# Counting one-hots by one half-precision compare for up to eight steps, in a three-layer graph network

## The chip, the cores and the metric

One core of one Trainium2 chip runs the whole kernel in one launch. The metric is the device time of one execution in microseconds (us). Times of before come from three executions and from one execution taken by the hardware profiler.

## What is computed

A graph of 12,500 nodes with 128 features and 200,000 edges, sorted by target node, goes through a layer norm and a ReLU, then through three graph convolutions, and the result is added to the input:

```python
def _sage_conv(x, src, dst, Wl, bl, Wr):
    agg = jax.ops.segment_sum(x[src], dst, num_segments=x.shape[0])
    deg = jax.ops.segment_sum(jnp.ones_like(dst, dtype=x.dtype), dst, num_segments=x.shape[0])
    mean = agg / jnp.maximum(deg, 1.0)[:, None]
    return mean @ Wl + bl + x @ Wr
...
h = jnp.maximum(_layernorm(x, axis=-1), 0.0)
h = relu(batchnorm(sage_conv(h)))   # 128 -> 256 features
h = relu(batchnorm(sage_conv(h)))   # 256 -> 256
x = x + sage_conv(h)                # 256 -> 128
```

## The kernel before

The edges are cut into 1563 tiles of 128. In each layer a **body** handles 20 tiles (16 in the last layer) in four **parts**. For a part GpSimd (POOL) issues five indirect DMAs (`gather`, L650), each of which fetches 128 source rows into one of 20 places of `ring` by the indices in `idx_now`. VectorE (DVE) makes a narrow one-hot of the 32 target places in reach of each tile (`hots`, through `one_hots`, L1167). TensorE (PE) multiplies rows and one-hot, ten weight loads and ten matmuls in the profile's rows for a part (`sum_part`, L876). DVE adds the five results to the sums (`accumulate`, L1192). ScalarE (ACT) stages the indices of a part for the next body as soon as PE has summed that part (L754), and POOL waits for them. So POOL can be up to four parts ahead of PE.

Layer 0 has 79 bodies. Beside its gathers it builds `edge_count`, a table by which layers 1 and 2 handle the low-numbered targets with dense matmuls in place of gathers. The table has 46 groups of 64 targets. It comes from 2208 **steps**. In a step, two one-hots stand against each other: `low_hot` (128 values, an edge's source modulo 128) and `code_hot` (392 values, four targets times 98 source blocks), both half precision. PE multiplies them (`count_edges`, L894), ACT writes the sums away (L767), and SP stores them once for 64 targets.

The order of the work is written by hand in `first_bodies`. Bodies 0 to 8 make the tables `low_all` and `code_all`, one value a step (`keep_codes`). Bodies 9 to 22 hold the first 544 steps, in parts of 6 to 32 steps. Bodies 23 to 46 hold 48 steps each, twelve a part. Bodies 47 to 62 hold 32 each, eight a part. Bodies 63 to 78 count degrees instead (`window_degrees`, L1214 to L1220). In a part, every engine goes through its own list: DVE makes the counting one-hots of the part, then adds the part's sums, then makes the narrow one-hots of the part for the next body; PE sums the part and then counts it.

`count_hots` (L1309 to L1323) has 16 slots for one-hots. It makes the low one-hots of up to 16 steps by one compare whose value is read as a 32-bit number with step 0 (L1167), and then each code one-hot by an instruction of its own with a per-partition scalar (L1321). It waits on `s_count_step` until PE has used the slots. PE waits in `count_edges` (L879 to L896) for all steps of a part if there are at most 16, and step by step otherwise.

Of the kernel before, what the change touches and what calls it, by code (L numbers as in the profile page):

```python
# [6 lines left out]
P = 128  # L7
# [11 lines left out]
STEPS = KCH * P  # L19
# [32 lines left out]
COUNTED_C = 6  # L52
COUNTED = COUNTED_C * P
SLOTS = 16
CODES = BLOCKS * GN
GROUPS_HB = HB // GN

# [3 lines left out]
SEGMENTS = ((0, 1, 4, 0), (1, 2, 2, 6), (2, 4, 2, 5), (4, 6, 2, 4), (6, 30, 1, 3), (30, 46, 1, 2))  # L61
assert sum(FIRST_CAPS) % SLOTS == 0 and all(GROUPS_HB * cap % SLOTS == 0 for *_, cap in SEGMENTS)

# [7 lines left out]
STEP_COLS = -(-COUNT_STEPS // 256) * 256  # L71
# [5 lines left out]
def gnn_kernel(nc, x, src, dst, Wl0, bl0, Wr0, g0, b0, Wl1, bl1, Wr1, g1, b1, Wl2, bl2, Wr2, out):  # L77
    f32 = mybir.dt.float32
    f16 = mybir.dt.float16
# [3 lines left out]
    ALU = mybir.AluOpType  # L83
    ACT = mybir.ActivationFunctionType
    ds = bass.ds

    ctx = ExitStack()
    with ctx:
        def sb(name, shape, dt=f32):
            return ctx.enter_context(nc.sbuf_tensor(name, shape, dt))  # L90

        def sem(name):
            return ctx.enter_context(nc.semaphore(name))
# [15 lines left out]
        area = sb("area", [P, PADDED])  # L109
# [14 lines left out]
        iota_row = sb("iota_row", [P, P])  # L124
        iota_code = sb("iota_code", [P, CODES], f16)
        part_col = sb("part_col", [P, 1])
# [58 lines left out]

        rel_f = area[:, 0:STEPS]
        window_loc, window_blk, window_i, window_blk_i = (area[:, STEPS + k * W * KCH:STEPS + (k + 1) * W * KCH] for k in range(4))
        low_all, code_all = (area[:, 2 * STEPS + k * STEP_COLS:2 * STEPS + (k + 1) * STEP_COLS] for k in range(2))
        bound_row, tile_row = (area[:, 2 * STEPS + k * STEP_COLS:2 * STEPS + (k + 1) * STEP_COLS] for k in range(2, 4))
        hot_at = 2 * STEPS + 2 * STEP_COLS  # L190
        low_hot = area[:, hot_at:hot_at + SLOTS * P // 2].bitcast(f16).rearrange("p (s n) -> p s n", n=P)
        code_hot = area[:, hot_at + SLOTS * P // 2:hot_at + SLOTS * (P + CODES) // 2].bitcast(f16).rearrange("p (s n) -> p s n", n=CODES)
        assert hot_at + SLOTS * (P + CODES) // 2 <= PADDED

        at_place = area[:, hot_at:hot_at + SLOTS * (P + CODES) // 2].bitcast(f16)
        degree_hot = [at_place[:, k * KCH * (P + BLOCKS):(k + 1) * KCH * (P + BLOCKS)].rearrange("p (c n) -> p c n", n=P + BLOCKS)
                      for k in range(2)]
        here = at_place[:, 2 * KCH * (P + BLOCKS):2 * KCH * (P + BLOCKS) + STEPS]
        assert 2 * KCH * (P + BLOCKS) + STEPS <= SLOTS * (P + CODES)
        h0T_stage = area[:, 2 * STEPS:2 * STEPS + DEPTH * CH].rearrange("p (u c) -> p u c", c=CH)  # L200
# [11 lines left out]
        ps = ctx.enter_context(nc.psum_tensor("ps", [P, 8, 512], f32))  # L212
# [72 lines left out]
        s_count_hot = sem("s_count_hot")  # L285
# [72 lines left out]
        def group(g):  # L358
            turns = CHUNKS // DEPTH
            return g * turns // GROUPS * DEPTH, CHUNKS if g == GROUPS - 1 else (g + 1) * turns // GROUPS * DEPTH  # L360
# [254 lines left out]
        def _(pool):  # L615
# [12 lines left out]
            pool.memset(ones_half[:, :], 1.0).then_inc(s_const, 1)  # L628
            pool.iota(iota_code[:, :], [[1, CODES]], base=0, channel_multiplier=0, **f).then_inc(s_const, 1)

# [214 lines left out]
        def _(pe):  # L845
# [33 lines left out]

            def count_edges(groups, step, hb, half, caps):  # L880
                n = sum(caps[k] for k in groups)
                if n <= SLOTS:
                    pe.wait_ge(s_count_hot, step + n)
                at = 0 if not isinstance(step, int) else step
                slot = sum(caps[:groups[0]])
                for k in groups:
                    if not (isinstance(hb, int) and hb == 0 and k < 4):

                        pe.wait_ge(s_count_ev, hb * GROUPS_HB + (k - 3))
                    for c in range(caps[k]):  # L890
                        if n > SLOTS:
                            pe.wait_ge(s_count_hot, at + 1)
                            at += 1
                        nc.tensor.matmul(ps[:, 4 + k % 4, 0:CODES], low_hot[:, slot % SLOTS, :], code_hot[:, slot % SLOTS, :],  # L894
                                         start=(c == 0), stop=(c == caps[k] - 1)).then_inc(s_count_step, 1)
                        slot += 1  # L896
# [31 lines left out]
            def body_0(i, counting):  # L928
# [3 lines left out]
                if isinstance(i, int):  # L932
# [4 lines left out]
                    if i == TABLE_BODIES - 1:  # L937
                        pe.wait_ge(s_insides, 1)
                        nc.tensor.matmul(ps[:, 3, 0:1], ones[:, :], tally[:, 7:8], start=True, stop=True).then_inc(s_total, 1)
            first_bodies(pe, body_0, count_edges, sum_degrees)  # L940

            def sum_late(layer):
# [142 lines left out]
        def _(dve):  # L1085
            V = nc.vector
            done = {s_dve: 0, s_sort: 0}

            def link(ins, s=s_dve):
                done[s] += 1  # L1090
                ins.then_inc(s, 1)
                dve.wait_ge(s, done[s])
# [65 lines left out]
            for g in range(GROUPS):  # L1158
                first, end = group(g)
# [4 lines left out]
            def one_hots(out, numbers, values):  # L1164

                n, w = values.shape[1], numbers.shape[1]
                return V.tensor_tensor(out, numbers.rearrange("p (a w) -> p a w", a=1).to_broadcast([P, n, w]),  # L1167
                                       values.rearrange("p (n a) -> p n a", a=1).to_broadcast([P, n, w]), ALU.is_equal)
# [126 lines left out]
            def keep_codes(j):  # L1295
                at, n = STEP_CHUNKS[j]
                dve.wait_ge(s_picked, j + 1)
                rel, ok = picked_rel[:, 0:n], picked_in[:, 0:n]
                V.tensor_copy(low_all[:, at:at + n], ps[:, 5, 0:n])
                link(V.tensor_tensor(rel, ps[:, 3, 0:n], bound_row[:, at:at + n], ALU.subtract))  # L1300
                link(V.tensor_scalar(ok, rel, 0.0, None, ALU.is_ge))
                link(V.scalar_tensor_tensor(out=ok, in0=rel, scalar=float(GN), in1=ok, op0=ALU.is_lt, op1=ALU.mult))
                V.reduce_sum(tally[:, 2 + j:3 + j], ok, mybir.AxisListType.X)
                link(V.tensor_tensor(rel, ps[:, 4, 0:n], rel, ALU.add))
                dve.sem_inc(s_codes, 1)
                link(V.scalar_tensor_tensor(out=rel, in0=rel, scalar=1.0, in1=ok, op0=ALU.add, op1=ALU.mult))
                link(V.tensor_scalar(code_all[:, at:at + n], rel, 1.0, None, ALU.subtract))

            def count_hots(groups, step, hb, half, caps):  # L1309
                n = sum(caps[k] for k in groups)  # L1310
                slot = sum(caps[:groups[0]])
                done = 0
                while done < n:
                    at = (slot + done) % SLOTS
                    count = min(n - done, SLOTS - at)
                    if not isinstance(step, int) or step + done + count > SLOTS:

                        dve.wait_ge(s_count_step, step + (done + count - SLOTS))
                    one_hots(low_hot[:, at:at + count, :], iota_code[:, 0:P], low_all[:, ds(step + done, count)])
                    for c in range(count):  # L1320
                        V.tensor_scalar(code_hot[:, at + c, :], iota_code[:, :], code_all[:, ds(step + (done + c), 1)], None,  # L1321
                                        ALU.is_equal).then_inc(s_count_hot, 1)
                    done += count  # L1323

            def body_0(i, counting):
# [26 lines left out]
            for u in range(DEPTH):  # L1352

                dve.wait_ge(s_h0T_out[u], 16 * uses(CHUNKS, u, DEPTH))
            first_bodies(dve, body_0, count_hots, window_degrees)
            dve.wait_ge(s_acc[0], BODIES[0] * PER_BODY[0])

# [179 lines left out]
```

## Time and profile before

| | |
|---|---|
| three executions | 5080.62, 5089.15, 5098.46 us (median 5089.15) |
| profiled execution | 5089.54 us, of it 5087.7 us in the span |
| mean granted TensorE clock | 0.767 of full speed |
| busy in the span | PE 3720.6 us, DVE 2314.3, ACT 697.4, POOL 3573.8 |
| counting of steps (first to last compare) | 370 to 1900 us of the span |

Busy time is the time in which an engine had an instruction in work; waits, register work and DMA issue by a queue don't count. A row of grouped instructions gives, behind the bar, the busy time in us and the mean duration of one in ns (durations of neighbours overlap a little on DVE), and then the idle time just before them with what ended it. A row of the timeline begins with start and duration in us.

### The profile page before, as it was taken

What the parts mean: (1) busy time and instruction counts of PE and PEld (TensorE: products, weight loads), DVE (VectorE), ACT (ScalarE), POOL (GpSimd) and SP (SyncE); (2) the same over time, 40 slices, a digit from 0 to 9 for tenths busy, and PEclk for the clock granted to TensorE, in tenths of its full rate; (3) what the DMA queues carried; (4) which work ended last, traced back from release to release, by engine and by line L of the source; (5) the groups of instructions that cost most, each with busy time, mean ns of one, the idle gap of its engine ahead of it and who ended that gap; (6) DMA issues with size and microseconds to landing.
All of it is one profiled execution on the core that took longest, in us unless ns stands there. A gap on an engine that the chain in (4) does not pass through costs nothing.

```text
span 5087.7 us, 70057 instructions
## 1 busy us (share of the span) xinstructions
PE 3720.6 (73%) x16512; PEld 2527.7 (50%) x16512; DVE 2314.3 (45%) x7909; ACT 697.4 (14%) x1817; POOL 3573.8 (70%) x3567
## 2 busy tenths in 40 slices
PE   2446766666666654447899999999988688888776
PEld 1234444444444444446766666666658344444446
DVE  4447767877876667776422222222226122222222
ACT  3001112232233330002300000000002000000002
POOL 2777777777777777772277777777773677777774
PEclk6566666676666565557999999999989788888887
DMA  6112234444444443113667777677766988888886
GB/s 174 47 51 73 97 100 157 162 147 147 163 157 172 175 163 110 48 48 68 227 196 203 204 208 205 200 205 202 203 208 197 245 218 214 216 214 220 207 222 199
DMA packets 781606, 848.84 MB, mean 167 GB/s; under 512 B 69895, under 2 KB 676505, under 8 KB 774394
## 3 DMA queue, kind: packets, MB, share of 16 engines
q1 hardware_dynamic: 654570, 560.41, 36.4%
q0 software_dynamic: 123712, 285.69, 20.0%
q10 hardware_dynamic: 3152, 1.06, 0.1%
q14 instruction: 138, 1.13, 0.1%
q8 instruction: 34, 0.56, 0.0%
HBM read 634.91 MB, written 211.98 MB: 166 GB/s over the span
## 4 chain that ended last, share of the span: by engine, by line
PE 41%; issue 19%; DVE 14%; POOL 11%; DMA 9%; DVEq 4%; SPq 1%; ACT 0%; POOLq 0%; ACTq 0%
PE ps L876 14%; PE ps L1007 13%; POOL ring L650 10%; PE ps L894 6%; DMA ring<-table,idx_now 6%; DVE area L1321 6%; DVE big L1192 2%; PE ps L1034 2%; PE ps L1049 2%; DVEq L1195 1%; DVE area L1167 1%; DVE wrong L1217 1%; DVE area L1220 1%; DVEq L1321 1%; PE ps L902 1%
## 5 line engine op out<-in xcount | busy, mean ns | idle before, releaser
L650 POOL DMA_INDIRECT ring<-table,idx_now x3376 | 3419.6, 1013 | 1175.5 <-issue 1083.1
L876 PEld LDWEIGHTS ps<-onehot,ring 128*128 128x128 f32 x8712 | 1309.8, 230 | 900.3 <-issue 833.3
L876 PE MATMUL ps<-onehot,ring 128*128 128x32 f32 x8712 | 1296.3, 305 | 624.7 <-issue 300.5
L1192 DVE TENSOR_TENSOR big<-big,ps 128x32 f32 (+1 forms) x3376 | 668.0, 198 | 2324.7 <-PE ps L876 1919.6
L1007 PE MATMUL ps<-area 128*128 128x512 f32 (+1 forms) x2744 | 1374.8, 646 | 24.2 <-DMA area<-table 23.3
L894 PE MATMUL ps<-area 128*128 128x392 f16 x2208 | 688.7, 491 | 323.1 <-DVE area L1321 322.7
L1007 PEld LDWEIGHTS ps<-area 128*128 128x128 f32 x2744 | 552.8, 214 | 562.1 <-issue 538.4
L894 PEld LDWEIGHTS ps<-area 128*128 128x128 f16 x2208 | 287.6, 138 | 619.8 <-issue 546.6
L754 ACT ACTIVATE idx_now<-idx_all 128x5 int32 (+3 forms) x716 | 147.5, 207 | 3247.9 <-PE ps L876 3236.6
L1321 DVE TENSOR_SCALAR area<-iota_code,area 128x392 f16<-128x392 f16 x2208 | 570.9, 329 | 0.0
L767 ACT ACTIVATE big<-ps 128x392 f32<-128x392 f32 x736 | 362.0, 498 | 689.8 <-PE ps L894 687.9
L1167 DVE TENSOR_TENSOR area<-iota_code,area 128x1024 f16<-128x1024 f16 (+6 forms) x315 | 397.8, 1263 | 104.9 <-PE ps L894 77.9
L1167 DVE TENSOR_TENSOR onehot<-iota_row,rel_all 128x160 f32<-128x160 f32 (+1 forms) x716 | 226.2, 317 | 22.7 <-issue 8.6
L689 POOL MEMSET big<- 128x512 f32 (+2 forms) x50 | 36.3, 726 | 252.7 <-ACT ring L797 252.7
L902 PE MATMUL ps<-area 128*98 128x128 f16 x416 | 51.9, 314 | 184.4 <-DVE area L1220 184.4
L902 PEld LDWEIGHTS ps<-area 128*98 128x98 f16 x416 | 45.2, 200 | 188.8 <-DVE area L1220 188.8
L1049 PE MATMUL ps<-ring,w 128*128 128x256 f32 x392 | 86.4, 384 | 19.4 <-DMA ring<-input 19.4
L1220 DVE TENSOR_SCALAR area<-iota_code,area,wrong 128x98 f16<-128x98 f16 x416 | 93.7, 338 | 4.4 <-DVE wrong L1217 2.2
L1034 PE MATMUL ps<-w,ring 128*128 128x256 f32 x392 | 87.2, 386 | 7.6 <-ACT ring L797 7.6
L1049 PEld LDWEIGHTS ps<-ring,w 128*128 128x128 f32 x392 | 75.5, 193 | 30.6 <-issue 20.1
L1434 DVE BATCH_NORM_STATS2 stats<-big (+2 forms) x196 | 72.8, 414 | 28.1 <-ACT big L782 28.0
L1034 PEld LDWEIGHTS ps<-w,ring 128*128 128x128 f32 x392 | 76.1, 194 | 18.7 <-issue 8.0
(133 smaller groups left out, 1273.5 us busy)
## 6 DMA issues: line engine op xcount, KB each, us to landing
edge_count<-big SPq DMA_DIRECT2D x46, 3136.0 KB
area<-edge_count SPq DMA_DIRECT2D x98, 1472.0 KB
area<-edge_count SPq DMA_DIRECT2D x98, 960.0 KB, 6.1
ring<-table,idx_now POOLq DMA_INDIRECT x3376
area<-table SPq DMA_DIRECT2D x98, 256.0 KB, 6.7
ring<-input SPq DMA_DIRECT2D x98, 256.0 KB, 2.7
input<-ring SPq DMA_DIRECT2D x48, 512.0 KB, 3.7
area<-table SPq DMA_DIRECT2D x98, 128.0 KB
```

Of the source, the lines that this page charges most:

```text
L650: pool.indirect_dma_start(out=ring[:, g * n + j, 0:width], out_offset=None, in_=table[layer][:, :], in_offset=bass.IndirectOffsetOnAxis(ap ...
L754: nc.scalar.activation(idx_now[:, g, 0:n], idx_all[:, ds(i * PER_BODY[layer] + (FIRST[layer] + g * n), n)], ACT.Copy).then_inc(s_idx[layer ...
L767: nc.scalar.activation(count_half[:, half, :, k * GN:(k + 1) * GN], ps[:, 4 + k % 4, 0:CODES].rearrange("p (s n) -> p s n", n=GN), ACT.Cop ...
L876: last = nc.tensor.matmul(to[:, m * W:(m + 1) * W], ring[:, k, m * P:(m + 1) * P], onehot[:, k, :], start=True, stop=True)
L894: nc.tensor.matmul(ps[:, 4 + k % 4, 0:CODES], low_hot[:, slot % SLOTS, :], code_hot[:, slot % SLOTS, :], start=(c == 0), stop=(c == caps[k ...
L902: nc.tensor.matmul(degree_ps, hots[:, c, P:P + BLOCKS], hots[:, c, 0:P], start=isinstance(w, int) and w == 0 and c == 0, stop=isinstance(w ...
L1007: last = nc.tensor.matmul(dense_ps(layer, f, k)[:, 0:(end - h) * HB].rearrange("p (h c) -> p h c", c=HB), unit_rows[b][layer][:, s, f * P: ...
L1034: last = nc.tensor.matmul(ps[:, u, j * HID:(j + 1) * HID], h_stage[:, u, k, j * P:(j + 1) * P], w1[:, 0, k, :], start=(k == 0), stop=(k == 1))
L1049: last = nc.tensor.matmul(ps[:, u, m * CH:(m + 1) * CH], w1[:, 1, k, m * P:(m + 1) * P], own1[:, u, k, :], start=(k == 0), stop=(k == 1))
L1167: return V.tensor_tensor(out, numbers.rearrange("p (a w) -> p a w", a=1).to_broadcast([P, n, w]), values.rearrange("p (n a) -> p n a", a=1 ...
L1192: V.tensor_tensor(sums, sums, step, ALU.add).then_inc(s_acc[layer], 1)
L1321: V.tensor_scalar(code_hot[:, at + c, :], iota_code[:, :], code_all[:, ds(step + (done + c), 1)], None, ALU.is_equal).then_inc(s_count_hot, 1)
```

## The change

`low_all` and `code_all` hold half-precision numbers now, each value twice, side by side, in the room that one 32-bit value took. `count_hots` goes by chunks of at most eight steps that don't cross a multiple of eight slots. For a chunk it makes all low one-hots by one compare and all code one-hots by a second one. In both, all operands are half precision, and the value is read as a pair, again and again. PE waits once for each chunk.

```diff
+LANES = 8
...
-        low_all, code_all = (area[:, 2 * STEPS + k * STEP_COLS:2 * STEPS + (k + 1) * STEP_COLS] for k in range(2))
+        low_all, code_all = (area[:, 2 * STEPS + k * STEP_COLS:2 * STEPS + (k + 1) * STEP_COLS].bitcast(f16)
+                             .rearrange("p (s a) -> p s a", a=2) for k in range(2))
...
             def count_edges(groups, step, hb, half, caps):
                 n = sum(caps[k] for k in groups)
-                if n <= SLOTS:
-                    pe.wait_ge(s_count_hot, step + n)
-                at = 0 if not isinstance(step, int) else step
-                slot = sum(caps[:groups[0]])
+                first, slot = sum(caps[:groups[0]]), sum(caps[:groups[0]])
...
                     for c in range(caps[k]):
-                        if n > SLOTS:
-                            pe.wait_ge(s_count_hot, at + 1)
-                            at += 1
+                        if slot == first or slot % LANES == 0:
+                            pe.wait_ge(s_count_hot, step + min(n, slot - first + LANES - slot % LANES))
...
             def keep_codes(j):
...
-                V.tensor_copy(low_all[:, at:at + n], ps[:, 5, 0:n])
+                twice = lambda a: a.rearrange("p (n a) -> p n a", a=1).to_broadcast([P, n, 2])
+                V.tensor_copy(low_all[:, at:at + n, :], twice(ps[:, 5, 0:n]))
...
-                link(V.tensor_scalar(code_all[:, at:at + n], rel, 1.0, None, ALU.subtract))
+                link(V.tensor_scalar(code_all[:, at:at + n, :], twice(rel), 1.0, None, ALU.subtract))
...
             def count_hots(groups, step, hb, half, caps):
...
                     at = (slot + done) % SLOTS
-                    count = min(n - done, SLOTS - at)
+                    count = min(n - done, LANES - at % LANES)
...
-                    one_hots(low_hot[:, at:at + count, :], iota_code[:, 0:P], low_all[:, ds(step + done, count)])
-                    for c in range(count):
-                        V.tensor_scalar(code_hot[:, at + c, :], iota_code[:, :], code_all[:, ds(step + (done + c), 1)], None,
-                                        ALU.is_equal).then_inc(s_count_hot, 1)
+                    for hots, w, values in ((low_hot, P, low_all), (code_hot, CODES, code_all)):
+
+                        shape = [P, count, w // 2, 2]
+                        ins = V.tensor_tensor(hots[:, at:at + count, :].rearrange("p s (n a) -> p s n a", a=2),
+                                              iota_code[:, 0:w].rearrange("p (b n a) -> p b n a", b=1, a=2).to_broadcast(shape),
+                                              values[:, ds(step + done, count), :].rearrange("p s (b a) -> p s b a", b=1).to_broadcast(shape),
+                                              ALU.is_equal)
+                    ins.then_inc(s_count_hot, count)
                     done += count
```

## Rows read from the trace of the kernel before

**Rows 1.** Busy time by stretch: us, PE, PEld, DVE, ACT, POOL, PEclk, DMA, GB/s
```profile
370.00:798.40 428.40, 288.47 (x1202) 184.83 (x1202) 302.62 (x1041) 68.20 (x173) 334.80 (x308) 0.63 0.29 93
798.40:1500.20 701.80, 476.57 (x2080) 302.42 (x2081) 557.98 (x1845) 208.50 (x476) 544.06 (x480) 0.68 0.43 155
1500.20:1900.00 399.80, 255.63 (x1081) 172.79 (x1080) 261.91 (x901) 128.10 (x300) 310.81 (x292) 0.62 0.47 169
```

**Rows 2.** Groups on POOL in these three stretches, then L650's durations min/median/max
```profile
L650 POOL DMA_INDIRECT ring<-table,idx_now x308 | 336.3, 1092 | 93.9 <-issue 90.2 <-ACT idx_now L754 3.7
...
L650 POOL DMA_INDIRECT ring<-table,idx_now x480 | 544.1, 1133 | 157.7 <-issue 142.1 <-ACT idx_now L754 15.7
...
L650 POOL DMA_INDIRECT ring<-table,idx_now x292 | 310.8, 1064 | 89.0 <-issue 85.7 <-ACT idx_now L754 3.4
...
L650 POOL DMA_INDIRECT ring<-table,idx_now x3376: 941/947/5132, 123.6 to 4987.6; - x199
```

**Rows 3.** Timeline, gathers and wide compares at eight steps a part
```profile
1624.14 1.22 DVE L1167 TENSOR_TENSOR area<-iota_code,area 128x1024 f16<-128x1024 f16 x1
1624.19 1.99 POOL L650 DMA_INDIRECT ring<-table,idx_now  x1 [0.30 <-issue]
...
1631.48 0.94 POOL L650 DMA_INDIRECT ring<-table,idx_now  x1 [0.30 <-issue]
1631.72 1.23 DVE L1167 TENSOR_TENSOR area<-iota_code,area 128x1024 f16<-128x1024 f16 x1 [2.78 <-issue]
1632.73 1.04 POOL L650 DMA_INDIRECT ring<-table,idx_now  x1 [0.30 <-issue]
```

**Rows 4.** Timeline, first and last of 221 gathers begun under a wide compare
```profile
370.16 2.28 DVE L1167 TENSOR_TENSOR area<-iota_code,area 128x2048 f16<-128x2048 f16 x1
370.73 2.53 POOL L650 DMA_INDIRECT ring<-table,idx_now  x1 [0.30 <-issue]
...
1896.45 1.22 DVE L1167 TENSOR_TENSOR area<-iota_code,area 128x1024 f16<-128x1024 f16 x1
1896.67 1.82 POOL L650 DMA_INDIRECT ring<-table,idx_now  x1 [0.31 <-issue]
```

**Rows 5.** Timeline, gathers begun under code one-hots, twelve steps a part
```profile
1303.84 2.86 DVE L1321 TENSOR_SCALAR area<-iota_code,area 128x392 f16<-128x392 f16 x12
1304.72 2.10 POOL L650 DMA_INDIRECT ring<-table,idx_now  x1 [1.93 <-ACT idx_now L754]
...
1324.74 3.15 DVE L1321 TENSOR_SCALAR area<-iota_code,area 128x392 f16<-128x392 f16 x12
1325.95 0.95 POOL L650 DMA_INDIRECT ring<-table,idx_now  x1 [0.30 <-issue]
```

**Rows 6.** Timeline, two DVE instructions in a row while degrees are counted
```profile
2028.04 1.08 DVE L1214 TENSOR_SCALAR area<-area,iota_row 128x1664 f16<-128x1664 f32 x1
2028.56 1.37 POOL L650 DMA_INDIRECT ring<-table,idx_now  x1 [0.30 <-issue]
2029.04 1.89 DVE L1167 TENSOR_TENSOR area<-iota_code,area 128x1664 f16<-128x1664 f16 x1
```

**Rows 7.** Groups by form, 798.4 to 1500.2 us: compares, then PE's counting
```profile
L1321 DVE TENSOR_SCALAR area<-iota_code,area 128x392 f16<-128x392 f16 x1132 | 292.8, 329 | 0.0
...
L1167 DVE TENSOR_TENSOR area<-iota_code,area 128x1536 f16<-128x1536 f16 x45 | 79.3, 1762 | 74.9 <-PE ps L894 68.3 <-issue 6.6
...
L1167 DVE TENSOR_TENSOR area<-iota_code,area 128x512 f16<-128x512 f16 x46 | 31.4, 683 | 0.0
...
L894 PE MATMUL ps<-area 128*128 128x392 f16 x1130 | 351.8, 494 | 225.4 <-DVE area L1321 225.4
```

**Rows 8.** Groups by form, whole span: other compares that write 16-bit numbers
```profile
L1292 DVE TENSOR_SCALAR big<-area,step_no 128x512 bf16<-128x512 f32 x24 | 10.1, 488 | 0.1
L1287 DVE TENSOR_SCALAR big<-area,first_node 128x2304 bf16<-128x2304 f32 x6 | 8.1, 1415 | 0.0
```

## The prediction

> **What bounds the kernel now.** I read the busy time by stretch first. Counting fills the span from 370 to 1900 us, and POOL is the engine to look at: 335 of 428 us, then 544 of 702, then 311 of 400 [rows 1]. DVE is busier only in the middle stretch, where a part has twelve steps.
>
> The groups on POOL come next. Its 1080 gathers there take 1191.2 us, and nearly all idle time before them is "issue", about 0.30 us a gather: POOL waits for nobody. Only in the middle stretch is there more, 157.7 us where 480 x 0.30 us make 144, so 12 to 14 us (I take 12), most of it for indices that hang on PE [rows 2]. An undisturbed gather takes 0.945 us [rows 2] and the next starts 1.25 us after it [rows 3]. So POOL sets the pace: 20 gathers make at least 25 us a body. The rest of a body is gathers that last longer: 1191.2 - 1080 x 0.945 = 171 us in all.
>
> The timeline says what lengthens them. A gather that starts while a wide compare with two operands in SBUF runs (L1167) ends 0.82 us after that compare: the one at 1624.19 ends at 1626.18, the compare at 1625.36. A gather that started first isn't touched: 0.94 us at 1631.48, with the compare from 1631.72 on [rows 3]. I went through all such pairs, 221 from the first to the last of the counting [rows 4]. 214 of those gathers are late, by 149 us together. The other 22 us of the 171 lie mostly under code one-hots, which hold a gather now and then (2.10 us) but mostly let it by (0.95 us) [rows 5].
>
> **A price for being held.** By rows 3 a compare of duration D catches a gather that starts in its first D - 0.125 us, call that D', and keeps it to the end. A gather starts every 1.25 us. If nothing ties the two together, the mean wait for a compare is D' x D' / 2.5 below 1.25 us, and D' - 0.625 above. I count the old compares from the code and price them at 143 ns + 1.054 ns an element (from 512 in 683 ns and 1536 in 1762 ns [rows 7]). 48 chunks of twelve steps cost 1.01 us each, 48 of eight 0.48, 48 of four 0.12 in bodies 23 to 46: 77 us. 64 of eight make 31 us in bodies 47 to 62. The mixed chunks of bodies 9 to 22 make 34 us. Sum 142 us; the trace shows 149. The rule holds well enough to use it.
>
> **The change, part by part.**
>
> The code one-hots (L1321) go: 2208 instructions at 292.8 / 1132 = 0.259 us [rows 7], so 2.07 us for eight. In their place stands one compare of 8 x 392 = 3136 elements. The trace has no compare of two tensors that are both half precision, so I bound it. Slow end: the two-operand row, 3.45 us by the line above. Fast end: compares that write 16-bit numbers with one tensor operand, 223 ns + 0.517 ns an element (512 in 488 ns, 2304 in 1415 ns [rows 8]), which makes 1.84 us. I take the fast end: elements of 16 bits in adjacent pairs on all sides are nearer to these rows, where a nanosecond also yields two elements, than to L1167, whose value is a 32-bit number read with step 0. Low compare of eight by the same line: 0.75 us (slow end 1.22). Neighbours on DVE overlap by 0.08 us [rows 6], so a chunk of eight takes 2.51 us where it took 1.22 + 2.07 = 3.29; a chunk of four 1.43.
>
> "VectorE: DVE Perf Modes" of the Trainium skill (the perf-mode tier table) gives 1224 ns for a bf16 tensor_tensor of 2048 elements, two a cycle. By that figure I estimate 1.79 us for 3136, and a forecast some 8 us lower.
>
> DVE gets about 1 us a part shorter at twelve steps. None of that lies on POOL's path: DVE is busy 558 / 96 = 5.8 us a part there, PE 5.0 [rows 1], against 6.25 us for five gathers without any wait. The later PE wait for eight steps in place of twelve lets PE start earlier; the matmuls behind it, ACT's staging and so POOL gain at most the 12 us above. PE's 225 us of waiting for L1321 [rows 7] shrink beside POOL's work.
>
> What counts is how long compares hold gathers. A chunk is now two two-operand compares in a row. Rows 6 show such a neighbourhood: the gather held by the first ends 0.81 us after it, though the second had begun, so a held gather slips in between. It ends 0.82 us after the low compare, the next starts 0.30 us later, and the code compare, being longer than 1.25 us, always catches one. For eight steps: a start in the first 0.625 us (half the cases) waits 0.31 us on average and its successor 0.51; a start later in the cycle (0.67 to 1.25 us) waits till 2.51, 1.43 on average. Mean: 1.09 us. The same working gives 0.68 for six steps and 0.37 for four.
>
> By the code there are 201 chunks of eight (41 + 96 + 64 in the three stretches of bodies), 12 of six, 120 of four and 18 small ones (0.15 each): 201 x 1.09 + 12 x 0.68 + 120 x 0.37 + 3 = 275 us, where the old compares cost 149. That is +126. The holding by code one-hots goes, -20 (of 22; the narrow one-hots keep theirs), and so do the 12 us of waiting for indices. Net **+94 us**.
>
> Twice-written values: ten instructions of L1299 and L1307 write 512 elements more each, at most 0.54 us by the slow line, 5 us in bodies 3 to 7. POOL's gathers cover it, and without that cover it would cost those 5 us. I take 0. Chunks that wait for slots (L1315 to L1317) ask PE for no more than before: also 0.
>
> The sum is made against the profiled execution: 5089.5 (span 5087.7 and 1.8 around it, 0.4 over the median) + 94 = 5183, rounded to **5180**.
>
> **What the time hangs on.** DVE's start of a chunk hangs on PE, PE's on landed gathers, so the phase can lock rather than spread. The best phase costs 0.51 us for eight steps and 0 for four, 103 us in all: 5089.5 - 149 + 103 - 32 = 5011. The worst (1.72 for eight, 1.31 for six, 0.9 for four) costs 468 and gives 5376. Since the spread-out mean fitted the old compares, most of the chance lies within 5110 to 5260.
>
> **Rivals.**
>
> (a) *The new compares don't hold gathers.* Place: the gathers of L650 that start under the two compares of `count_hots`. Then 149 + 20 + 12 = 181 us go: about **4910**. It decides the sign as soon as the new compares hold gathers for less than those 181 of my 275 us. For it: no row shows a compare with both operands in half precision. Against it: rows 3 and 4, where every compare of two SBUF tensors holds them, f16 against f32. "SBUF — State Buffer" of the Trainium skill ("Who interferes with whom") speaks on both sides: a two-input Vector instruction contends with a GpSimd instruction that reads SBUF, yet it says that tensor_copy stalled DMAs and tensor_tensor did not, by inference because writing descriptors needs only the write side. By that last remark this rival would be right; rows 3 and 4 disagree, 214 of 221. Chance 0.12.
>
> (b) *The compares run one element at a time.* The change then doesn't do what it says. Chunks of eight take 1.22 + 3.45 - 0.08 = 4.59 us and hold 2.70 us, of four 1.05, in all about 700: 5089.5 - 149 - 32 + 700 = **5610**. For it: the pair is read again and again. "Vector Engine (DVE) Microarchitecture Reference" (5.1) has one element read 16 times run at the slow rate, but rates a row of two adjacent 16-bit elements as fast; no run here shows either. Chance 0.08.
>
> (c) *No gather slips in between the two compares.* Then a chunk of eight holds 2.385 - 0.625 = 1.76 us, of four 0.68, in all 455: **5365**. Against it: rows 6. Chance 0.06.
>
> My forecast's mechanism has the remaining 0.74: 0.60 on the slower side, 0.05 within 0.3% (15 us, about what a measurement of this kernel can tell from no change), 0.09 faster through a good phase.
>
> **How the numbers follow.** Faster: 0.12 + 0.09 = 0.21. Same: 0.05. Slower: 0.60 + 0.08 + 0.06 = 0.74. The range 5000 to 5365 leaves out (a) and (b), 0.20 together.
>
> **What would show it.** Right: code compares of 3136 elements near 1.8 us; gathers that end 0.82 us after a code compare, one for nearly each chunk of eight; 370 to 1900 us longer by about 94 us, with POOL idle only for "issue"; gathers at 1191 + 106 us; DVE less busy in the counting by some 190 us (201 x 0.78 for eights, 120 x 0.29 for fours). The phase was wrong if durations fit and the mean hold of a chunk of eight is far from 1.09 us. Wrong in kind: gathers of 0.945 us under code compares (a), code compares over 3 us (b), gathers held over both compares (c), or POOL idle behind ACT's indices, which would make another engine the bound.

## The result and the profile after

The change made the kernel slower: ratio 1.0123 to before, 95% interval 1.0097 to 1.0149 (median 5155.69 against 5093.81 us, four executions each). That is 62 us; the forecast was 94 us, with 5180 us inside a range of 5000 to 5365. The profiled execution took 5152.61 us, of it 5150.8 in the span, 63.1 us more than before.

The busy time by stretch, with the ends of the stretches moved to where the same steps end now (the last compare starts at 1953 us), answers [rows 1]; columns as there:

```profile
370.00:798.40 428.40, 273.38 (x1171) 177.18 (x1171) 244.28 (x562) 66.09 (x167) 338.19 (x297) 0.63 0.28 91
798.40:1520.00 721.60, 448.38 (x2108) 287.01 (x2108) 452.05 (x952) 210.88 (x480) 574.68 (x483) 0.72 0.42 151
1520.00:1957.00 437.00, 245.71 (x1074) 163.02 (x1073) 213.79 (x480) 126.82 (x300) 346.16 (x299) 0.69 0.43 155
```

DVE, the engine whose work was cut, is busy 910 us in place of 1122 over the counting. The counting still takes 57 us longer. POOL is busy in 1259 us of it, where it was busy in 1191, with nearly the same number of gathers.

All 1580 gathers of layer 0 in one row, first of the kernel before, then of the one after (group on POOL, 120 us to the last gather of the layer):

```profile
L650 POOL DMA_INDIRECT ring<-table,idx_now x1580 | 1715.3, 1086 | 592.1 <-issue 566.0 <-ACT idx_now L754 26.0
```

```profile
L653 POOL DMA_INDIRECT ring<-table,idx_now x1580 | 1790.7, 1133 | 580.3 <-issue 569.3 <-ACT idx_now L757 11.0
```

This pair of rows is the whole result. The same gathers last 75.4 us longer, POOL idles 11.8 us less, and 63.6 us remain, against 63.1 us of difference between the spans. Layers 1 and 2 add nothing that shows.

The groups of the new compares (four of sixteen widths) answer [rows 7]:

```profile
L1322 DVE TENSOR_TENSOR area<-iota_code,area 128x3136 f16<-128x3136 f16 x201 | 359.1, 1787 | 0.0
...
L1322 DVE TENSOR_TENSOR area<-iota_code,area 128x1024 f16<-128x1024 f16 x201 | 138.2, 688 | 8.0 <-PE ps L893 7.7 <-issue 0.4
L1322 DVE TENSOR_TENSOR area<-iota_code,area 128x1568 f16<-128x1568 f16 x120 | 116.3, 969 | 0.0
L1322 DVE TENSOR_TENSOR area<-iota_code,area 128x512 f16<-128x512 f16 x120 | 50.4, 420 | 0.0
```

A compare of 3136 elements takes 1.79 us, so the change does what it says. Its price stands in the timeline of the kernel after, at eight steps a part, which answers [rows 3]. A row with x2 is the low and the code compare in one, low compare first:

```profile
1721.21 2.39 DVE L1322 TENSOR_TENSOR area<-iota_code,area 128x1024 f16<-128x1024 f16 x2
1721.89 2.52 POOL L653 DMA_INDIRECT ring<-table,idx_now  x1 [0.30 <-issue]
...
1730.79 2.39 DVE L1322 TENSOR_TENSOR area<-iota_code,area 128x1024 f16<-128x1024 f16 x2 [0.30 <-PE ps L893]
1730.97 1.33 POOL L653 DMA_INDIRECT ring<-table,idx_now  x1 [0.30 <-issue]
1732.61 1.40 POOL L653 DMA_INDIRECT ring<-table,idx_now  x1 [0.30 <-issue]
```

The gather of 1721.89 starts under the code compare and ends at 1724.41, 0.81 us after the compare's end at 1723.60. The one of 1730.97 starts under the low compare (0.69 us, to 1731.48), ends 0.82 us after it and has so slipped in between; the next starts at 1732.61 under the code compare and ends 0.83 us after that. Going through all of them, I find that each of the 201 compares of 3136 elements holds exactly one gather, for 195 us together.

PE changed as well (groups on PE, 370 to 1957 us); the first row answers the last of [rows 7]:

```profile
L893 PE MATMUL ps<-area 128*128 128x392 f16 x2200 | 617.9, 450 | 39.5 <-DVE area L1322 39.3
L879 PE MATMUL ps<-onehot,ring 128*128 128x32 f32 x2150 | 393.3, 342 | 578.0 <-issue 292.7 <-DMA ring<-table,idx_now 283.2 <-DVE onehot L1166 1.9
```

Over the counting PE waits 39 us for one-hots where it waited 323, and 283 us for rows to land where it waited 25. The wait moved from DVE to the gathers.

### The profile page after: what moved, and what is told of

The parts are those of the page before. It is cut to its first block, busy times and chain, and to the rows that moved or that the text cites. A ratio compares the mean times of both kernels' runs of the same rounds, so it can differ in the third digit from the quotient of the medians.

```text
span 5150.8 us, 66859 instructions
## 1 busy us (share of the span) xinstructions
PE 3672.7 (71%) x16507; PEld 2502.3 (49%) x16512; DVE 2104.5 (41%) x6120; ACT 697.9 (14%) x1817; POOL 3648.0 (71%) x3567
## 4 chain that ended last, share of the span: by engine, by line
PE 35%; POOL 27%; issue 21%; DMA 9%; DVE 5%; DVEq 1%; SPq 1%; ACT 1%; POOLq 0%; ACTq 0%
POOL ring L653 27%; PE ps L879 13%; PE ps L1006 13%; DMA ring<-table,idx_now 6%; PE ps L893 2%; PE ps L1048 2%; PE ps L1033 2%; DVE wrong L1216 1%; DVE area L1219 1%; DVE big L1191 1%; PE ps L901 1%; PE ps L1076 1%; DMA table<-area 1%; PE ps L979 1%; PE ps L986 1%
## 5 line engine op out<-in xcount | busy, mean ns | idle before, releaser
L653 POOL DMA_INDIRECT ring<-table,idx_now x3376 | 3493.8, 1035 | 1165.1 <-issue 1086.8
L879 PE MATMUL ps<-onehot,ring 128*128 128x32 f32 x8712 | 1322.4, 309 | 1018.2 <-DMA ring<-table,idx_now 518.2
L1322 DVE TENSOR_TENSOR area<-iota_code,area 128x3136 f16<-128x3136 f16 (+6 forms) x702 | 665.4, 1005 | 8.0 <-PE ps L893 7.7
L893 PE MATMUL ps<-area 128*128 128x392 f16 x2208 | 620.7, 451 | 39.5 <-DVE area L1322 39.3
L800 ACT ACTIVATE ring<-big,bn_shift,bn_scale 128x512 f32 (+2 forms) x100 | 74.5, 799 | 63.4 <-DMA input<-ring 51.2
```

What stands on the lines that cost most here:

```text
L653: pool.indirect_dma_start(out=ring[:, g * n + j, 0:width], out_offset=None, in_=table[layer][:, :], in_offset=bass.IndirectOffsetOnAxis(ap ...
L879: last = nc.tensor.matmul(to[:, m * W:(m + 1) * W], ring[:, k, m * P:(m + 1) * P], onehot[:, k, :], start=True, stop=True)
L1322: ins = V.tensor_tensor(hots[:, at:at + count, :].rearrange("p s (n a) -> p s n a", a=2), iota_code[:, 0:w].rearrange("p (b n a) -> p b n ...
```

## Experiments

Theory H says that a gather which starts under a two-operand compare in SBUF is held to its end, and that the time is POOL's. The rivals are named in the expectations. The median of before was 5071 to 5074 us in these runs, some 20 us under that of the first series, so ratios are compared, and absolute figures of the expectations are read as 20 us too high. The row of the change, and the gathers of before, are of the first series.

| kernel | time us | ratio to before (95%) | gathers of layer 0, busy us |
|---|---|---|---|
| before | 5071 to 5074 | 1 | 1715.3 |
| the change | 5155.69 | 1.0123 (1.0097 to 1.0149) | 1790.7 |
| e1_waits | 5062.54 | 0.9986 (0.9976 to 0.9995) | 1696.8 |
| e2_low | 4948.18 | 0.9758 (0.9742 to 0.9775) | 1590.3 |
| e3_code | 5200.24 | 1.0249 (1.0231 to 1.0267) | 1847.0 |
| e4_twos | 4966.10 | 0.9788 (0.9767 to 0.9809) | 1608.6 |
| e5_fours | 4983.39 | 0.9820 (0.9798 to 0.9842) | 1628.4 |
| e6_single | 5635.64 (one execution) | | 2279.4 |
| e7_psum | 5181.10 (one execution) | | 1545.8 |
| e8_low4 | 4919.46 | 0.9705 (0.9689 to 0.9721) | 1563.8 |
| e9_degrees | 4899.61 | 0.9662 (0.9646 to 0.9678) | 1545.4 |
| e10_part_wait | 5149.32 | 1.0151 (1.0135 to 1.0168) | 1798.6 |

### Is it the compare, or where its operands lie?

e6_single reads each value once with step 0:

```diff
-    ... values[:, ds(step + done, count), :].rearrange("p s (b a) -> p s b a", b=1).to_broadcast(shape),
+    ... values[:, ds(step + done, count), 0:1].to_broadcast([P, count, w]),
```

> As the change, but the value is read once with step 0 in place of as a pair (still half precision). If the pair is what makes the compare fast, 3136 elements take 3.3 to 3.5 us and 1024 take 1.2. H: a chunk of eight then holds 2.7 us and one of four 1.05, some 700 us in place of 243: about 5610 us. Rival T (half precision alone is enough for the speed, the second copy does nothing): 5155 us, 1.79 us.

e7_psum does the same, and the row of numbers to compare with lies in PSUM, as 32-bit numbers:

```diff
+                        link(V.tensor_copy(ps[:, 3, 0:CODES], iota_code[:, :]))
...
-    ... iota_code[:, 0:w].rearrange("p (b n) -> p b n", b=1).to_broadcast([P, count, w]),
+    ... ps[:, 3, 0:w].rearrange("p (b n) -> p b n", b=1).to_broadcast([P, count, w]),
```

> As the change, but the row of numbers that both compares read lies in PSUM (32-bit), and the value is read once with step 0, so each compare has one operand in SBUF and should take about one element a cycle (3.3 to 3.5 us for 3136). H: no gather is held (late gathers under 20 us in the counting), the pace is DVE's at twelve steps a part: about 5245 us (5150 to 5330). Rival L (any long compare holds gathers, wherever its operands are): 5550 us or more, with late gathers of some 600 us.

The compares of e6_single by form:

```profile
L1321 DVE TENSOR_TENSOR area<-iota_code,area 128x3136 f16<-128x3136 f16 x201 | 687.2, 3419 | 0.0
...
L1321 DVE TENSOR_TENSOR area<-iota_code,area 128x1024 f16<-128x1024 f16 x201 | 245.2, 1220 | 5.9 <-PE ps L893 5.9
```

Its gathers:

```profile
L653 POOL DMA_INDIRECT ring<-table,idx_now x1580 | 2279.4, 1443 | 581.5 <-issue 574.2 <-ACT idx_now L757 7.2
```

The compares of e7_psum:

```profile
L1321 DVE TENSOR_TENSOR area<-ps,area 128x3136 f16<-128x3136 f32 x201 | 685.8, 3412 | 0.0
...
L1321 DVE TENSOR_TENSOR area<-ps,area 128x1024 f16<-128x1024 f32 x201 | 244.3, 1215 | 5.9 <-PE ps L893 5.9
```

Its gathers:

```profile
L653 POOL DMA_INDIRECT ring<-table,idx_now x1580 | 1545.8, 978 | 851.7 <-issue 544.0 <-ACT idx_now L757 307.8
```

Its timeline under four compares in a row:

```profile
1500.39 6.84 DVE L1321 TENSOR_TENSOR area<-ps,area 128x512 f16<-128x512 f32 x4
1501.17 0.94 POOL L653 DMA_INDIRECT ring<-table,idx_now  x1 [0.30 <-issue]
1502.41 0.94 POOL L653 DMA_INDIRECT ring<-table,idx_now  x1 [0.30 <-issue]
1503.66 0.94 POOL L653 DMA_INDIRECT ring<-table,idx_now  x1 [0.30 <-issue]
1504.91 0.94 POOL L653 DMA_INDIRECT ring<-table,idx_now  x1 [0.30 <-issue]
```

Two kernels with compares of the same length (3419 and 3412 ns) differ by 454 us. With both operands in SBUF the gathers last 734 us longer; with one in PSUM they run at 0.94 us under 6.84 us of compares, and none is held by them. Rival L falls: the length of a DVE instruction does nothing by itself. The type of the row differs as well, but the compares of before mix 32-bit values with half precision and hold gathers all the same. In e7_psum DVE is the bound at twelve steps a part (busy 668 of the 722 us from 798 to 1520), and POOL waits 308 us for indices, 26 us before.

e6_single also settles the second copy: half precision alone leaves 3136 elements at 3419 ns, the pair brings 1787. Rival T falls. The forecast of 5610 us from holds of 2.70 and 1.05 us came within 26 us, or 46 with the 20 us taken off; the trace has 2.81 and 1.16.

### Which of the two compares does it?

e2_low keeps the pair compare for the low one-hots and gives each code one-hot its own instruction again:

```diff
-                    for hots, w, values in ((low_hot, P, low_all), (code_hot, CODES, code_all)):
+                    for hots, w, values in ((low_hot, P, low_all),):
...
+                    for c in range(count):
+                        V.tensor_scalar(code_hot[:, at + c, :], iota_code[:, :], code_all[:, ds(step + (done + c), 1)], None,
+                                        ALU.is_equal).then_inc(s_count_hot, 1)
```

> As the change, but each code one-hot by its own single-operand instruction as before; only the low one-hots come from the compare of half-precision pairs (0.69 us for eight). H: low compares hold 0.13 us for each of 201 eights and 0.04 for 120 fours, some 30 us, and the code one-hots some 24 as before, where before had 173; idle for indices goes: about 4965 us (4940 to 5000), late gathers 50 to 70 us in the counting. Rival C (whatever writes the code one-hots holds gathers, in one piece or in many): 5100 us or more. Rival W: 5140 or more.

e3_code is the other half: the 32-bit low compare of before, the pair compare for the code one-hots.

```diff
+                    one_hots(low_hot[:, at:at + count, :], iota_code[:, 0:P], low_all[:, ds(step + done, count)])
+                    for hots, w, values in ((code_hot, CODES, code_all),):
```

> As the change, but the low one-hots by the 32-bit compare of before (1.22 us for eight); code one-hots by the pair compare (1.79 us). H with a gather that slips in between the two compares: 0.55 + 0.45 us for a gather caught by the low compare and its successor, mean 1.04 us for a chunk of eight, as in the change: 5145 to 5190 us. Rival A (holds simply add: 0.56 for the low compare and 0.97 for the code compare): about 5250 us.

The gathers of e2_low:

```profile
L653 POOL DMA_INDIRECT ring<-table,idx_now x1580 | 1590.3, 1007 | 583.9 <-issue 560.9 <-ACT idx_now L757 23.0
```

The gathers of e3_code:

```profile
L653 POOL DMA_INDIRECT ring<-table,idx_now x1580 | 1847.0, 1169 | 580.0 <-issue 563.8 <-ACT idx_now L757 16.1
```

e2_low is 2.4% faster than before: the same change without its code compare. The gathers are 125 us shorter than before, 200 us shorter than with the change. Rival C falls: code one-hots written in many single-operand pieces hold little. e3_code is slower than the change, and lies over its range. A chunk of eight holds 0.34 us in the low compare and 0.88 in the code compare, 1.21 in place of the 1.04 expected from a gather that slips in and spread-out starts, and under the 1.53 of rival A. Fours hold 0.38, where they hold 0.19 in the change. So the slipping in holds up, the spread-out start less well: the 52 eights right behind a four hold 1.50 us on average, the 52 with a four behind them 1.07 and the 80 that stand alone 1.12.

### How much does the length of a chunk matter?

```diff
-LANES = 8
+LANES = 2
```

This is e4_twos; e5_fours has 4.

> As the change with chunks of two steps in place of eight. H: a pair of compares ends after 0.76 us and holds 0.09 us on average; 1104 of them make some 95 us where the change has 243: about 5005 us (4980 to 5040). Rival W (waits and small chunks cost): slower than the change, 5160 us or more.

> As the change with chunks of four steps. H: compares of 0.42 and 0.97 us, end after 1.30 us, mean hold 0.19 (as measured for the fours of the change) to 0.32 us (spread-out phase); 552 of them make 105 to 177 us where the change has 243: 5020 to 5090 us. Rival W: slower than the change, 5155 us or more.

Compares of e4_twos:

```profile
L1322 DVE TENSOR_TENSOR area<-iota_code,area 128x784 f16<-128x784 f16 x1101 | 617.0, 560 | 37.1 <-issue 37.1
L1322 DVE TENSOR_TENSOR area<-iota_code,area 128x256 f16<-128x256 f16 x1101 | 314.5, 286 | 28.4 <-issue 27.8 <-PE ps L893 0.6
```

Compares of e5_fours:

```profile
L1322 DVE TENSOR_TENSOR area<-iota_code,area 128x1568 f16<-128x1568 f16 x537 | 520.6, 970 | 0.0
L1322 DVE TENSOR_TENSOR area<-iota_code,area 128x512 f16<-128x512 f16 x537 | 227.7, 424 | 6.2 <-issue 4.9 <-PE ps L893 1.3
```

Shorter chunks mean more DVE work (617 + 315 us of these compares in e4_twos) and more waits, and the kernel is still 2.1% faster than before. Both results lie under their ranges as written; with the 20 us taken off, e4_twos is inside (4960 to 5020) and e5_fours 17 us under. Holds were smaller than a spread-out start makes them: 0.06 us for a chunk of two (0.09 expected), 0.15 for one of four (0.19 to 0.32). For fours in a row the reason is this: chunks follow each other every 1.22 us (0.42 + 0.97 less twice the overlap), and the next gather starts 1.12 us (0.82 + 0.30) after a chunk that held one, so it comes too near the end of the next chunk to be held. The trace bears it out: the 199 fours that begin a part with another four behind them hold 0.38 us each, and of 310 fours right behind another four 309 hold nothing.

### Do the waits matter?

e1_waits has the chunks and PE waits of the change with the compares of before.

```diff
-                    for hots, w, values in ((low_hot, P, low_all), (code_hot, CODES, code_all)):
...
+                    one_hots(low_hot[:, at:at + count, :], iota_code[:, 0:P], low_all[:, ds(step + done, count)])
+                    for c in range(count):
+                        V.tensor_scalar(code_hot[:, at + c, :], iota_code[:, :], code_all[:, ds(step + (done + c), 1)], None,
+                                        ALU.is_equal).then_inc(s_count_hot, 1)
```

> The chunks of eight and the PE waits of the change, with the compares of before (32-bit low value, one instruction a code one-hot). Theory H (a gather that starts under a compare with two operands in SBUF is held to its end; the time is POOL's): the chunks of twelve become eight and four, 0.85 -> about 0.74 us of hold for each of 48, and the 12 us in which POOL waits for indices go; so -10 to -25 us against before, about 5070 us. Rival W (the added time of the change comes from the waits by eight and the smaller chunks): near the changed kernel, 5140 us or more.

e10_part_wait undoes the PE waits alone, in parts of at most 16 steps:

```diff
-    pe.wait_ge(s_count_hot, step + min(n, slot - first + LANES - slot % LANES))
+    pe.wait_ge(s_count_hot, step + (n if n <= SLOTS else min(n, slot - first + LANES - slot % LANES)))
```

> As the change, but PE waits once for all steps of a part of at most 16, as before, in place of once for eight. H: POOL's gathers set the pace and PE stands behind them; ratio to before as for the change, 1.012 (1.006 to 1.018). Rival W (the waits by eight carry the change, for better or worse): the ratio moves by more than 0.006 either way.

Neither moves the time by as much as 0.3%: 0.9986 for the waits and chunks without the new compares, and 1.0151 for the new compares without the waits, whose interval overlaps that of the change. Rival W falls. e1_waits gained less than I expected (8 us, not 10 to 25), and its timeline shows one reason:

```profile
1282.42 1.22 DVE L1165 TENSOR_TENSOR area<-iota_code,area 128x1024 f16<-128x1024 f16 x1
1282.93 2.68 POOL L652 DMA_INDIRECT ring<-table,idx_now  x1 [0.30 <-issue]
1283.55 1.94 DVE L1320 TENSOR_SCALAR area<-iota_code,area 128x392 f16<-128x392 f16 x8
```

The gather should have been let go at 1283.64, with the low compare. It ends at 1285.61, so it was kept until about 1284.8, through five or six of the single-operand code one-hots. Gathers begun under wide compares are late by 149 us together in before and by 145 in e1_waits. Of that, gathers let go with their compare make 143 us and 82, and gathers kept on like this the rest: 6 for 6 us in before, 46 for 63 us in e1_waits. The trace of before is of the first series, so this comparison is a rough one.

### A version that beats both

e8_low4 is e2_low with `LANES = 4`. e9_degrees also replaces the degree count's wide compare:

```diff
-                one_hots(hots[:, :, 0:P], iota_code[:, 0:P], window_loc[:, ds(w * KCH, KCH)])
+                for c, m in ((0, 5), (5, 4), (9, 4)):
+                    shape = [P, m, P // 2, 2]
+                    V.tensor_tensor(hots[:, c:c + m, 0:P].rearrange("p s (n a) -> p s n a", a=2),
+                                    iota_code[:, 0:P].rearrange("p (b n a) -> p b n a", b=1, a=2).to_broadcast(shape),
+                                    window_pairs[:, ds(w * KCH + c, m), :].rearrange("p s (b a) -> p s b a", b=1).to_broadcast(shape),
+                                    ALU.is_equal)
```

(`window_pairs` holds `window_loc` in half precision, each value twice.)

> As e2_low (pair compare for the low one-hots, single-operand instructions for the code one-hots), in chunks of four. H: low compares of 0.42 us hold 0.035 us each, 19 us for 552 in place of 27 in e2_low, and runs of four code one-hots hold a gather that is caught between them for less long than runs of eight; 10 to 15 us less than e2_low, ratio to before 0.973 (0.970 to 0.976). Rival D (more instructions make DVE the bound): ratio 0.976 or more, POOL idle for indices.

> As e8_low4, and the degree count's wide compare (1664 elements, 32-bit values, 1.88 us, 20 us of holds in 32 of them) made by three compares of half-precision pairs (640, 512, 512 elements, 0.49 and 0.42 us, 0.04 us each). H: 15 us less than e8_low4, ratio 0.970 (0.967 to 0.973). Rival: the degree bodies are bound by DVE or PE, not by holds, and the ratio stays at that of e8_low4.

The gathers of e9_degrees:

```profile
L654 POOL DMA_INDIRECT ring<-table,idx_now x1580 | 1545.4, 978 | 580.1 <-issue 563.0 <-ACT idx_now L758 17.1
```

e9_degrees takes 4899.61 us, 3.4% under before. Rival D falls: POOL waits no more for indices than before. e8_low4 gained about 27 us over e2_low, more than the 10 to 15 I gave it; from 1590.3 to 1563.8 us the gathers account for it. e9_degrees gained 20 more where I expected 15, 18 of them in the gathers, and lies just under its range. What is left in the gathers is 1545 - 1580 x 0.945 = 52 us, 15 of them under the other compare of the degree count (L1214 in before), which has one tensor operand.

Put together, span less busy time of the 1580 gathers is 3372 us before, 3360 after, and 3353 to 3362 in all other kernels but e7_psum, where DVE was the bound. Time followed held gathers over a range of 734 us.

## Why the prediction was right, and where a size was off

**The bound.** POOL's gathers set the pace of layer 0, and they still do: POOL idles for issue and for 11 us of indices, and that one row has 63.6 us where the spans differ by 63.1.

**The price of the code compare.** I took the fast end, 1.84 us, and the trace has 1.79; the low compare came at 0.69 where I had 0.75. The estimate from the perf-mode tier table in "VectorE: DVE Perf Modes" of the Trainium skill was 1.79 us; the trace agrees. "Vector Engine (DVE) Microarchitecture Reference" of the Trainium skill (5.1) has one 16-bit element that is read again and again run at the slow rate; the 3419 ns of e6_single agree.

**The hold.** Right in kind: a gather that starts under either compare ends 0.82 us after it and one slips in between (69 of the 72 that start under a low compare of eight). With one operand in PSUM no compare holds a gather, so with two tensor operands it matters that both lie in SBUF. But two operands are not the whole of it: the compare that holds the gather of rows 6, L1214, has one tensor operand (1664 elements in 1.08 us), and all 31 gathers of before that start under L1214 are held, 15 us together. "SBUF — State Buffer" of the Trainium skill ("Who interferes with whom") has two-input Vector instructions contend with GpSimd instructions that read SBUF; the holds agree. Its remark that tensor_tensor did not stall DMAs, with the reason inferred, disagrees with 201 of 201 code compares that hold a gather.

**The sum.** +94 forecast, +63 in the profiled executions. The mis-sized term is the new holds: 275 us forecast, 240 measured under the new compares. Chunks of eight have 1.05 us (0.97 + 0.08) for 1.09, 9 us in all. Chunks of four have 0.19 for 0.37, 22 us in all. My spread-out start was wrong for them, and the place of the four in its part decides it. In the timeline of after, an eight with a four behind it, then a four with an eight behind it (x4 is the four compares in one row):

```profile
1159.62 3.61 DVE L1322 TENSOR_TENSOR area<-iota_code,area 128x1024 f16<-128x1024 f16 x4
1160.08 1.04 POOL L653 DMA_INDIRECT ring<-table,idx_now  x1 [0.30 <-issue]
1161.43 1.40 POOL L653 DMA_INDIRECT ring<-table,idx_now  x1 [0.30 <-issue]
1163.13 0.95 POOL L653 DMA_INDIRECT ring<-table,idx_now  x1 [0.31 <-issue]
...
1166.06 3.61 DVE L1322 TENSOR_TENSOR area<-iota_code,area 128x512 f16<-128x512 f16 x4
1166.89 1.30 POOL L653 DMA_INDIRECT ring<-table,idx_now  x1 [0.30 <-issue]
```

The eight ends at 1162.01 and lets go the gather of 1161.43. The next one starts at 1163.13, 1.12 us after the eight and 0.10 before the four ends at 1163.23, and is not touched. So it goes with all 52 fours right behind an eight: they hold nothing. The 52 right in front of one hold 0.38 us each, like the one that holds the gather of 1166.89. That this meets the 0.37 is in part luck: 36 of the 60 fours that begin a part do so 0.4 to 0.6 us after a gather's start, so those starts aren't spread out. Two other kernels have longer fours, and the same arithmetic fits them: right behind an eight a four holds 0.24 us in e3_code and 1.05 in e6_single.

The other terms held: 149 us of old holds, 19 us under code one-hots and narrow ones (-20 forecast), 12 us of waiting for indices. That makes 240 - 149 - 19 - 12 = 60 us for the same gathers. The counting itself is 57 us longer because three gathers fewer start in it, 1075 for 1078. Of what remains of the 63, 3 us are holds in the degree count after it.

**Without a cost, as forecast:** PE's waits (e10_part_wait), DVE's shorter work (212 us less busy, 190 forecast), the tables with twice-written values (no later start of the first compare, 370.2 us before and 370.0 after).

**Rivals.** (a), no holds, has the opposite in all 201 compares. (b), slow compares, is what e6_single shows the change would have been without the second copy. (c), nothing slips in, is contradicted by the timeline of after.

## What to carry to other kernels

Before shortening work on an engine that isn't the bound, look at what it does to the engine that is: here DVE lost 212 us of work and the kernel gained 62 us, as the new instruction form held POOL's gathers longer. Where indirect gathers pace a stage, prefer short DVE instructions, or put one of two operands in PSUM, and price one that holds by its duration against the gaps between gathers. One operand is no safeguard by itself: the code one-hots of 0.26 us hold little, the compare of 1.08 us in the degree count holds every gather that starts under it. A mean over spread-out starts gave the right sign everywhere, but was up to a factor of two too high where chunks stand right behind one another: a chunk that holds a gather also sets when the next ones start.

## What was not expected of the hardware

A run of single-operand code one-hots mostly lets gathers by (0.95 us [rows 5]), but one that was caught can be kept on: in e1_waits such gathers last up to 2.70 us. Of the 46 there, 38 were kept 0.68 us or more past the usual end, and 37 of these had started about 0.51 or 0.74 us after their compare began, a distance of 0.23 us, which is also the spacing of the code one-hots; 14 others that started there were let go with the compare. No wide compare is needed: the 2.10 us of [rows 5] and eight gathers of e2_low were kept that started under a code one-hot. That points to a rhythm in which a waiting gather misses each gap between them; it was not tested alone and stays open, and so does why 46 gathers were kept in e1_waits and 6 in before with the same instructions. Where e8_low4 gained more than expected the traces do tell: its holds in the counting are 28 us less than those of e2_low, of which 24 us are of gathers begun under low compares (5 of them kept on) and 6 us of gathers begun under code one-hots; elsewhere it has 2 us more.
